# Bias rows loaded at the fifth early tile, row sends interleaved one at a time, last modulation in eight pieces

### Which function is being tuned?

```python
h = _layernorm(x) * (1 + ca) + sa
x = x + ga * attn_ref(h, ...)            # gated scan over the sequence
h = _layernorm(x) * (1 + cb) + sb        # second modulation
x = x + gb * ffn_ref(h, ...)
# ffn_ref: x is (4, 1024, 256), 8 experts, FFN_HIDDEN 1024
gate_scores = softmax(x @ Wg + bg)
topk_scores, topk_idx = top_k(gate_scores, 2)
topk_scores = topk_scores / (sum(topk_scores) + 1e-08)
for e in range(8):
    h = gelu(x @ W1[e] + b1[e])
    y = h @ W2[e] + b2[e]
    output = output + y * combine_w[..., e:e + 1]
```

### Which lines change?

The load of the bias rows of experts 1 to 7 is issued in SyncE's early loop at i = 4 instead of behind that loop. The eight sends of block 5 move from the end of the first half to tile 0, each behind one gelu. The sixteen sends of blocks 6 and 7, which came four together ahead of the first add of i = 2 to 5, come one at a time: one at the end of i = 1, four in each of i = 2, 3 and 4, three in i = 5. The modulation of the last block does one group of 128 rows per operation instead of two.

```diff
--- before.py
+++ after.py
@@ -464,15 +464,16 @@
                     load_w1(2)
                 if i == 3:
                     load_w2(2)
+                if i == 4:
+                    e.wait_ge(S["x2_scaled"], NG)
+                    e.wait_ge(S["x2_stored0"], 16 * (NG // 2))
+                    e.wait_ge(S["x2_stored1"], 16 * (NG // 2))
+                    e.dma_start(b2b[:, 1:E, :].rearrange("p e d -> p (e d)"),
+                                b2[1:E, :].rearrange("e d -> (e d)").partition_broadcast(128)).then_inc(S["b2_loaded1"], 16)
             e.reg_alu(r_pos, r_pos, r_end, ALU.min)
             e.reg_add(r_late[1], r_pos, -CAP)
             e.reg_mov(r_pos, r_late[0])
 
-            e.wait_ge(S["x2_scaled"], NG)
-            e.wait_ge(S["x2_stored0"], 16 * (NG // 2))
-            e.wait_ge(S["x2_stored1"], 16 * (NG // 2))
-            e.dma_start(b2b[:, 1:E, :].rearrange("p e d -> p (e d)"),
-                        b2[1:E, :].rearrange("e d -> (e d)").partition_broadcast(128)).then_inc(S["b2_loaded1"], 16)
             e.wait_ge(S["counts_ready"], 1)
             e.reg_load(r_last, nmint[0:1, 0:1])
             e.wait_ge(S["sent6"], 2 * SENT)
@@ -601,20 +602,25 @@
                 g = NG - 1
                 b = g // 2
                 e.wait_ge(S["x2_scaled_last"], half + 1)
-                hv = h2all[:, 4 * g + 2 * half:4 * g + 2 * half + 2, 0:D]
-                link(e, e.tensor_tensor(hv, hv, bc(mod(b, 4), 2), ALU.mult), "pool_own")
-                e.tensor_tensor(hv, hv, bc(mod(b, 3), 2), ALU.add).then_inc(S["h2_ready_last"], 1)
+                for j in range(4 * g + 2 * half, 4 * g + 2 * half + 2):
+                    hv = h2all[:, j, 0:D]
+                    link(e, e.tensor_tensor(hv, hv, mod(b, 4), ALU.mult), "pool_own")
+                    i = e.tensor_tensor(hv, hv, mod(b, 3), ALU.add)
+                i.then_inc(S["h2_ready_last"], 1)
 
             def send(g, half):
+                for n in range(4 * half, 4 * half + 4):
+                    send_one(g, n)
+
+            def send_one(g, n):
                 name = "sent0" if g < 4 else "sent4" if g == 4 else "sent5" if g == 5 else "sent6"
                 e.wait_ge(S["places_ready"], g + 1)
                 e.wait_ge(S["weights_ready"], g + 1)
                 e.wait_ge(S["pads_sent0"], 32)
                 e.wait_ge(S["pads_zeroed"], 16 * (E + 2))
-                for j in range(4 * g + 2 * half, 4 * g + 2 * half + 2):
-                    for p in (pos[:, 0, :], pos[:, 1, :]):
-                        e.indirect_dma_start(out=Xd, out_offset=bass.IndirectOffsetOnAxis(ap=p[:, j:j + 1], axis=0),
-                                             in_=h2all[:, j, :], in_offset=None).then_inc(S[name], 16)
+                j = 4 * g + n // 2
+                e.indirect_dma_start(out=Xd, out_offset=bass.IndirectOffsetOnAxis(ap=pos[:, n % 2, j:j + 1], axis=0),
+                                     in_=h2all[:, j, :], in_offset=None).then_inc(S[name], 16)
 
             for g in range(NG):
                 if g == 0:
@@ -640,10 +646,9 @@
                     e.wait_ge(S["pad_places"], 1)
                     e.wait_ge(S["pads_zeroed"], 16 * (E + 2))
                     pads_put(e, 0)
-                if g >= 2:
+                if 2 <= g < NG - 1:
                     send(g - 2, 0)
             g = NG - 1
-            send(g - 2, 1)
 
             due, grow, to_registers = counter(e, "pool", ("y_ready", "meta_copied", "y_sent0", "y_sent1", "gb_loaded"))
 
@@ -672,21 +677,35 @@
 
             e.wait_ge(S["main_done"], 16 * (NG - 1))
             gather()
+            for n in range(8):
+                e.wait_ge(S["gelu_done"], n)
+                send_one(g - 2, n)
+            late = iter([(g - 1, n) for n in range(8)] + [(g, n) for n in range(8)])
+
+            def next_send():
+                for g_, n in late:
+                    send_one(g_, n)
+                    return
+
             for i in range(NE):
                 if i == 0:
                     e.wait_ge(S["x2_stored0"], 16 * (NG // 2))
                     e.wait_ge(S["x2_stored1"], 16 * (NG // 2))
-                if i in (2, 3):
-                    send(g - 1, i - 2)
-                if i in (4, 5):
-                    send(g, i - 4)
+                if i >= 2:
+                    next_send()
                 add_first()
                 if i == 0:
                     ln2_modulate_half(0)
                     ln2_modulate_half(1)
+                if i >= 2:
+                    next_send()
                 due("y_ready", 1)
                 gather()
+                if i >= 2:
+                    next_send()
                 add_second()
+                if i >= 1:
+                    next_send()
 
             e.wait_ge(S["pad_places"], 2)
             e.wait_ge(S["few_ready"], 1)
```

### Where does the old version spend its time?

How to read it: one execution, slowest core, us unless ns; L and a number is a source line. 1 busy time by engine, 2 the same in 40 slices (tenths; PEclk the granted TensorE clock), 3 DMA queues, 4 the chain that set the end, 5 groups by cost and what they waited for, 6 DMA issues and landing times.

```text
span 734.0 us, 16194 instructions
## 1 busy us (share of the span) xinstructions
PE 693.3 (94%) x4856; PEld 640.8 (87%) x4856; DVE 503.5 (69%) x1751; ACT 419.7 (57%) x1058; POOL 400.1 (55%) x317
## 2 busy tenths in 40 slices
PE   5799999999999999999799999999999999999992
PEld 1578888788888889899699999999999999999992
DVE  5879779997978787778455565466775565565551
ACT  4556556456464656657345565565666566566560
POOL 1165536796757468458734463454755364464443
PEclk9899999999999999999899999999999999999996
DMA  8361011302202423365533633675643645443433
GB/s 302 116 233 48 11 59 57 105 31 87 81 8 88 136 84 101 99 143 115 150 69 61 134 64 60 128 185 138 169 72 66 159 95 125 72 66 65 73 67 45
DMA packets 50603, 72.77 MB, mean 99 GB/s; under 512 B 5968, under 2 KB 42396, under 8 KB 50528
## 3 DMA queue, kind: packets, MB, share of 16 engines
q0 software_dynamic: 16480, 27.28, 20.2%
q1 hardware_dynamic: 34048, 44.60, 19.4%
HBM read 48.85 MB, written 23.01 MB: 98 GB/s over the span
## 4 chain that ended last, share of the span: by engine, by line
PE 78%; DVE 9%; DMA 4%; issue 4%; POOL 2%; ACT 1%; SPq 0%; DVEq 0%; POOLq 0%; ACTq 0%
PE yb L1078 24%; PE mm L1068 22%; PE mm L973 19%; PE yb L998 6%; PE tp L1059 2%; DMA gbr<-mod_rows,xm 2%; PE tp L1032 2%; DVE ytmp L1520 1%; DMA x2b<-in_L_ffn_b 1%; PE tp L988 1%; DMA h2all<-in_L_wmod 1%; DVE hl L1499 1%; POOL gbr L653 1%; DVE ysb L1528 1%; PE tp L1009 1%
## 5 line engine op out<-in xcount | busy, mean ns | idle before, releaser
L905 ACT ACTIVATE hh<-mm,vT 128x256 fp32r<-128x256 f32 (+1 forms) x288 | 135.1, 469 | 140.5 <-PE mm L1068 136.2
L658 POOL DMA_INDIRECT out_x<-ysb,tokb x68 | 109.9, 1616 | 174.4 <-DVE ysb L1528 137.9
L1499 DVE TENSOR_TENSOR hl<-mm,hh 128x256 fp32r<-128x256 f32 (+1 forms) x288 | 116.2, 407 | 100.5 <-ACT mm L906 91.6
L1068 PE MATMUL mm<-fh,SH 128*128 128x256 f32 x576 | 164.7, 286 | 11.5 <-DVE hl L1499 11.2
L1068 PE MATMUL mm<-fl,SH 128*128 128x256 f32 x576 | 161.5, 280 | 0.0
L1068 PE MATMUL mm<-fh,SL 128*128 128x256 f32 x576 | 161.5, 280 | 0.0
L1078 PE MATMUL yb<-SH,hh 128*128 128x256 f32 x544 | 156.1, 287 | 0.0
L1078 PE MATMUL yb<-SL,hh 128*128 128x256 f32 x544 | 152.9, 281 | 0.0
L1078 PE MATMUL yb<-SH,hl 128*128 128x256 f32 x544 | 152.9, 281 | 0.0
L906 ACT ACTIVATE mm<-mm,vT 128x256 f32<-128x256 f32 (+1 forms) x288 | 126.5, 439 | 0.0
L1068 PEld LDWEIGHTS mm<-fh,SH 128*128 128x128 f32 x576 | 109.6, 190 | 14.4 <-DVE hl L1499 14.1
(11 more groups left out here) (226 smaller groups left out, 1159.9 us busy)
## 6 DMA issues: line engine op xcount, KB each, us to landing
xin<-disp_x SPq DMA_DIRECT2D x74, 132.0 KB
wraw<-in_L_ffn_W SPq DMA_DIRECT2D x8, 1024.0 KB, 5.9
h2all<-in_L_ffn_W SPq DMA_DIRECT2D x8, 1024.0 KB, 5.4
xb<-in_L_attn_x SPq DMA_DIRECT2D x8, 512.0 KB, 4.2
out_x<-x2b SPq DMA_DIRECT2D x8, 512.0 KB, 4.4
mb<-mod_rows SPq DMA_DIRECT2D x3, 768.0 KB, 6.2
wraw<-in_L_attn_W_ugg SPq DMA_DIRECT2D x1, 1536.0 KB, 11.5
gbr<-mod_rows,xm POOLq DMA_INDIRECT x74, 3.8
```

The costliest lines, as they stand in the source:

```text
L658: e.indirect_dma_start(out=out_rows, out_offset=bass.IndirectOffsetOnAxis(ap=tokb[:, j:j + 1], axis=0), in_=ysb[:, j, :], in_offset=None, ...
L905: e.activation(hh[:, f, c_], mm[f % 4][:, c_], ACT.Gelu_apprx_tanh, bias=bias)
L1068: i = e.matmul(mm[f % 4][:, 0:TE], a[:, k, f * 128:(f + 1) * 128], b[:, k, :], start=(k == 0 and t == 0), stop=(k == 1 and t == 2))
L1499: e.tensor_tensor(hl[:, f, w_], mm[f % 4][:, w_], hh[:, f, w_].bitcast(F32), ALU.subtract)\
```

### How fast was the old version?

| | |
|---|---|
| time, median of 3 runs | 737.98 us |
| the profiled execution's own time | 735.9 us |
| its span | 734.0 us |
| granted TensorE clock, mean | 0.983 |
| busy PE / PEld | 693.3 (94%) / 640.8 us (87%) |
| busy DVE / ACT / POOL | 503.5 (69%) / 419.7 (57%) / 400.1 us (55%) |
| chain that ended last | PE 78%, DVE 9%, DMA 4%, issue 4%, POOL 2% |

### Faster or slower?

Run time stayed within half a per cent, up by 0.26%.

The changed kernel takes 737.38 us (median) against 735.85 us for the kernel before on the same chips: ratio 1.0026, 95% interval 1.0017 to 1.0035. It is slower by 0.26%, 1.5 us by the medians. One of the 42 runs of the kernel before took 1696.74 us; it is left out of the ratio and hardly moves the median. Its profiled execution took 738.0 us, with a span of 736.2 us (before 735.9 and 734.0).

What follows compares the result with a forecast made beforehand. The prediction took TensorE to bound the kernel where the change acts. From 738.0 us it took 7.1 for the closed bias-row hole and added 6.3 for a new hole with slow matmuls: 737.2 us, range 734.3 to 740.0.

Steps and rivals of the forecast that it cites:

- The bias rows' wait: TensorE's hole at the fifth tile, where VectorE awaits the bias rows; issuing them two turns earlier gives minus 7.1 us.
- sends 15 and 16 fall behind tile 5's add: Send 16 starts at 372.1; the first counted tile's rows come at about 379.5, wanted at 374.0: new hole of 5.5 us.
- Slow matmuls behind it: Slow matmuls behind the new 5.5 us hole of TensorE bring its cost to about 6.3 us.
- the sign of the forecast: Whole kernel: 738.0 to 737.2 us; chances faster 0.36, same 0.43, slower 0.21.
- Nothing else changes the time: Whole kernel: the sum has only minus 7.1 and plus 6.3 us, with zero for block 5's sends and smaller modulations.
- The sends in tile 0 and the eight smaller modulations: Block 5's sends fill GpSimd's 9.23 us idle time in tile 0; modulations cost some tenths at most: zero.
- The strongest way to the slower side: The last scatter queues behind gathers and adds, landing after 5 us instead of 2.5: 740 us; no separate chance given.
- The time of 737.2 us: Whole kernel: 738.0 - 7.1 + 6.3 = 737.2 us, range 734.3 to 740.0.

### Why the kernel became slower, and what the prediction had right and wrong

The measured outcome is +0.26% (737.38 against 735.85 us). **Its main cause is that the change closes one hole of TensorE (a stretch in which it sits idle) and opens another of the same width one tile later, behind which more matmuls run at the low clock, so that all of the gain is given back.** The bias rows' early load takes away an idle stretch of 5.49 us and moves the turn of tile 5 from 369.13 to 361.55 us. The last two of the sixteen row sends now stand behind tile 5's first add; SyncE may not load the first counted tile's rows until all sends have landed, and TensorE sits idle for 5.52 us at tile 6's turn. Each half is shown alone. With only the bias rows moved, the kernel takes 731.52 us against 735.86. With everything but the bias rows changed, it takes 745.5 us. With the whole change and only the last two sends put ahead of that add, it takes 732.9 us. Without the smaller modulations and the move of block 5's sends, it is as slow as the whole change (ratio 1.0023). In the two traces the trade leaves the changed kernel 0.30 us behind; the largest piece of the rest is a pause of GpSimd ahead of the last adds, 1.91 instead of 0.58 us, whose cause isn't shown.

- *The bias rows' wait is worth 7.1 us.* Right (the rows that it names give 18.98 - 11.94 = 7.04). The turn of tile 5 came 7.58 us earlier; tile 5 itself became 6.78 us shorter (18.98 to 12.20), and 0.80 us had been gained by tile 4's turn.
- *By count, sends 15 and 16 fall behind tile 5's add; send 16 starts at 372.1, the rows are there at 379.5, TensorE wants them at 374.0, and a hole of 5.5 us opens.* Right: the send started at 371.98, landed 2.55 us later, SyncE's register work took 1.7 us (374.53 to 376.21), the turn came at 379.01 and the hole was 5.52 us. The Trainium skill, in "DMA: Bandwidth & Descriptors", section "Anatomy of one DMA", puts about 2 us of fixed cost on a DMA issued from GpSimd, mostly the receipt of the last write. The size agrees with the trace, 2.55 us for the whole send; how much of it is the receipt, no run here shows.
- *Slow matmuls behind it cost 0.8 us, 6.3 us in all.* This step failed; it is the term that was mis-sized. The four transposes and 18 matmuls at the turn took 1.11 + 3.85 us where the kernel before took 0.43 + 2.17 for the same work: 2.4 us, and 7.9 us in all. With the smaller parts put back they again took 1.12 + 3.85 us. The low clock had cost about 1.7 us in the old hole (the first three groups of six matmuls 1.65, 1.28 and 0.89 us against 0.72 each). The prediction shows no working for its 0.8 us; that is about what the first of these groups lost. In the new hole the clock fell later, and so stayed low later into the work. With the measured terms the sum is -7.6 + 7.9 = +0.3 us instead of -0.8, and the sign of the forecast turns.
- *Nothing else changes the time* (the sum has no further term). This failed too, in the traces at least. From the last turn of rows to the end the kernel before took 16.4 us and the changed one 17.6, because of the pause. It was long in all three traced kernels whose last two sends stand behind tile 5's add (1.91 us each), and 0.57 to 0.58 us in the other five. With it the sum is +1.6 us, near the timed +1.5.
- *The sends in tile 0 and the eight smaller modulations cost nothing.* It held within what the runs can tell: putting both back gave 1.0023 against 1.0026.
- *The strongest way to the slower side: the last send lands after 5 us instead of 2.5.* It didn't happen: 2.55 us. The time came out slower for other reasons, the clock and the pause.
- *The time of 737.2 us.* That it lies 0.2 us from the measured 737.38 is luck. It started from 737.98, the median of three runs, and the 42 runs beside the changed kernel gave 735.85 for the kernel before. From there the forecast difference of -0.8 us gives 735.1; measured was +1.5.

What stays open is, first, why the pause is long. In each of the eight traces a packet of instructions is loaded 1.1 to 1.5 us behind the pause's start. In the three long cases the add begins only after it (changed kernel: load at 724.6, pause to 725.05), in the others ahead of it (before: load at 723.3, pause to 722.73). This points to where the code lies, and not to its length: the kernel with the two last sends put ahead has the same operations and a short pause, and so has the kernel before with its four waits repeated ahead of every send, some 70 instructions more. It was not tried. Each kernel has one trace, so how many of the timed runs have the long pause isn't known. Second, the other 0.65 us of the spans' difference arises in the counted loops. From their first turn to the last the kernel before took 323.5 us and the changed one 324.1; the six experiments took 323.2 to 324.8, in no relation to their edits, so this is within the scatter of single executions.

The parts do not add: the bias rows alone give -4.3 us, the rest alone +9.6, together +1.5 and not +5.3. With the bias rows early, the four sends in a row ahead of the add already open a small hole (1.28 us) at tile 6, which the late sends replace by their own rather than add to.

### What carries over to other kernels?

When a stall on the critical path is removed, everything behind it is due earlier: look for the next thing that the engine will wait for (here a semaphore that counts all sends), and follow its last producer in program order. Spreading DMA issues evenly between other work delays the last of them, and a consumer that waits for all of them sees only the last; put the tail of such a series ahead of the next wait. Price a stall of TensorE with the slow matmuls behind it, and give that price as a range and not as what one earlier hole cost: here it was 1.5 to 2.8 us in six holes, and not in the order of their widths. Where the place that was changed explains less than the timed difference, look at the end of both traces too: here 1.3 us stood there.

### What did the runs show of the hardware?

Holes of like width cost differently. TensorE's granted clock went to half (1.2 GHz) at about 357.4 us in the kernel before, 1.9 us into the hole of 5.49 us, and at about 377.3 us in the changed one, 3.8 us into the hole of 5.52 us; it came back at about 364.2 and 384.1. The Trainium skill's "TensorE: Matmul & The Clock Gate", Part 1, gives the clock two levels, 1.2 and 2.4 GHz, and nothing between (a third level, which it names for three or more busy cores of a die, doesn't concern this kernel on one core). The slices agree, with 0.50 or 1.00 apart from those in which it changes. Between 30 and 700 us the eight traces have six stretches of low clock, each at one of these holes:

| kernel | hole, us | clock fell, us into it | clock low, us | matmuls lost, us |
|---|---|---|---|---|
| before, tile 5 | 5.49 | 1.9 | 6.8 | 1.7 |
| before, with its waits repeated ahead of every send, tile 5 | 3.36 | 2.2 | 6.8 | 2.8 |
| all changed but the bias rows, tile 5 | 6.53 | 5.0 | 6.8 | 2.4 |
| the same, tile 6's turn | 5.21 | 4.8 | 3.4 | 1.5 |
| changed, tile 6's turn | 5.52 | 3.8 | 6.8 | 2.4 |
| the two smaller parts put back, tile 6's turn | 5.61 | 4.3 | 6.8 | 2.4 |

The narrowest hole lost the most. After holes of 1.28 and 2.16 us the clock stayed at 1.00 and the 18 matmuls behind the turn took 2.17 us, as without a hole; only the four transposes took 0.66 instead of 0.44 us.

The row load behind the sends took 2.06 to 2.21 us in the three kernels with the last send late, and 3.28 to 3.58 us in the three with it early. In the latter GpSimd's second add of tile 5 starts during the load (at 373.27, with the load at 372.25 to 375.53 us, in the kernel with the bias rows alone); in the former it starts over 3 us ahead of the load. That the add's transfer slows the load fits this, but wasn't tried.
